# A four-block network kernel on one core: written-out instruction orders around two stage boundaries

**Trace summary.** The page is one execution under the profiler, slowest core; times in us unless marked ns, Lnnn a source line. Parts: engine busy times, 40 slices in busy tenths (PEclk is TensorE's granted clock), DMA queues, the critical chain, the costliest instruction groups (busy, mean ns, idle before and its releaser), DMA issues.

```text
span 1985.5 us, 30949 instructions
## 1 busy us (share of the span) xinstructions
PE 1805.3 (91%) x11218; PEld 1593.6 (80%) x11218; DVE 1495.1 (75%) x3879; ACT 1072.4 (54%) x1749; POOL 664.8 (33%) x953
## 2 busy tenths in 40 slices
PE   5889896999999999999929997789999499999996
PEld 4677775888888888888829997678898489999995
DVE  6666636799999999999847896389999556666663
ACT  3546443556656666656626663455655155555552
POOL 3333310122443333443442443124453512332332
PEclk8989998999999999999959999899999699999998
DMA  5535422012211222110133331333422322222210
GB/s 173 187 135 186 145 100 102 22 65 78 73 63 59 70 77 79 59 56 32 61 119 99 125 120 40 115 102 92 139 85 71 97 67 78 92 78 77 79 52 14
DMA packets 132607, 176.90 MB, mean 89 GB/s; under 512 B 11486, under 2 KB 115813, under 8 KB 132328
## 3 DMA queue, kind: packets, MB, share of 16 engines
q1 hardware_dynamic: 121704, 159.87, 25.1%
q0 software_dynamic: 10752, 15.06, 2.2%
HBM read 113.25 MB, written 76.51 MB: 96 GB/s over the span
## 4 chain that ended last, share of the span: by engine, by line
PE 80%; DVE 9%; DMA 4%; issue 3%; ACT 2%; POOL 2%; SPq 1%; POOLq 0%; DVEq 0%; ACTq 0%
PE ps L371 72%; PE ps L395 4%; PE ps L672 2%; DMA xa<-in_x 2%; DVE bst L1334 1%; PE ps L661 1%; POOL d_p L2108 1%; DVE f1l L1406 1%; SPq L2249 1%; DVE kl L1359 1%; DMA stage<-in_w 0%; DVE row_l L1413 0%; DVE hl L1422 0%; DMA stage<-in_W2T 0%; DMA pay<-d_p 0%
## 5 line engine op out<-in xcount | busy, mean ns | idle before, releaser
L371 PE MATMUL ps<-wslotA,fh 128*128 128x256 f32 x1792 | 329.1, 284 | 0.2
L1543 DVE TENSOR_TENSOR fl<-fF,fh 128x512 fp32r<-128x512 f32 x320 | 217.3, 684 | 104.3 <-ACT fF L1023 103.5
L371 PEld LDWEIGHTS ps<-wslotA,fh 128*128 128x128 f32 x1792 | 282.9, 191 | 6.0 <-DVE fl L1543 0.9
L371 PE MATMUL ps<-wslotA,fl 128*128 128x256 f32 x896 | 253.5, 283 | 0.0
L2103 POOL TENSOR_TENSOR smalls<-smalls,powers 128x4 f32<-128x4 f32 x88 | 27.5, 312 | 584.3 <-DVE smalls L1337 584.2
L2108 POOL DMA_INDIRECT d_p<-pay,sut x128 | 153.1, 1196 | 103.3 <-issue 51.7
L371 PE MATMUL ps<-x2h,wslotA 128*128 128x512 f32 x512 | 172.1, 397 | 0.2 <-DVE x2l L1359 0.2
L371 PEld LDWEIGHTS ps<-wslotA,fl 128*128 128x128 f32 x896 | 171.4, 191 | 0.0
L1022 ACT ACTIVATE fh<-ps,b1e 128x512 fp32r<-128x512 f32 x128 | 88.3, 690 | 147.5 <-PE ps L371 145.1
L371 PE MATMUL ps<-wslotB,fh 128*128 128x256 f32 x768 | 139.8, 283 | 0.0
L371 PE MATMUL ps<-eh,wslotB 128*128 128x512 f32 x384 | 127.4, 398 | 4.1 <-DVE el L1727 4.1
(11 more groups left out here) (345 smaller groups left out, 5088.3 us busy)
## 6 DMA issues: line engine op xcount, KB each, us to landing
stage<-in_w SPq DMA_DIRECT2D x16, 1024.0 KB, 5.5
d_p<-pay SPq DMA_DIRECT2D x24, 528.0 KB, 5.4
pay<-d_p SPq DMA_DIRECT2D x24, 528.0 KB, 3.8
d_x<-df SPq DMA_DIRECT2D x16, 516.0 KB, 3.6
xA<-d_x SPq DMA_DIRECT2D x16, 516.0 KB, 3.8
xa<-in_x SPq DMA_DIRECT2D x16, 512.0 KB, 6.4
d_h<-hh SPq DMA_DIRECT2D x16, 512.0 KB, 4.1
d_h<-hl SPq DMA_DIRECT2D x16, 512.0 KB, 2.8
```

Of the source, the lines that this page charges most:

```text
L371: return pe.matmul(o, a, b, start=start, stop=stop, skip_group_check=True)
L1543: ve.tensor_tensor(fl[n % 2][:, half(k)], fF[n % 2][:, half(k)], f32(fh[n % 2][:, half(k)]), ALU.subtract).then_inc(S["low"], 1)
```

**Starting point.**

- profiled execution: 1987.31 us, span 1985.5 us
- busy share: TensorE, its weight loads, VectorE, ScalarE, GpSimd: 91%, 80%, 75%, 54%, 33%
- TensorE busy 0 to 30 us, 30 to 250 us: 12.0, 193.7 us
- TensorE busy 290 to 340 us (the first pass ends, the main pass starts): 32.4 of 50 us
- TensorE busy 400 to 800 us (main pass): 400.0 of 400 us
- TensorE busy 990 to 1040 us (the main pass ends, the experts start): 14.6 of 50 us, granted clock 0.50 from 1000 to 1040 us
- GpSimd's `row_l<-kn,row_h`, 128x512: 32 of 1.62 us, 51.2 us in all
- VectorE's `f1l<-hf,f1h`, 128x512, up to 290 us: 32 of 0.93 us

**Task.**

```python
# block 1: windowed attention + memory + feed-forward
scores = einsum('bsh,bswh->bsw', x, k_win) / 16        # a window of 17 tokens
x1 = LN(x + softmax(scores) @ k_win)
kn = kv / norm(kv);  kp = kn @ Wi.T + bi               # every token (and 10 slots)
hdd = silu(silu(kp @ Wl1.T + bl1) @ Wl2.T + bl2)
pred = hdd @ mem_W.T + mem_b
grad_W = 2 / (n * m) * (pred - kp).T @ hdd             # a sum over ALL tokens
W_new = (1 - fgate) * mem_W + lrate * grad_W
mo = (hdd @ W_new.T + mem_b) @ Wo.T + bo               # needs the whole sum first
gate = sigmoid(concat([x1, mo]) @ Wg.T + bg)
x2 = LN(x1 + gate * x1 + (1 - gate) * mo)
x3 = LN(x2 + silu(x2 @ W1.T + b1) @ W2.T + b2)
# block 2: top-1 routing over 8 experts, a rank in each by a running sum over tokens
top1 = argmax(LN(x) @ gate_weight.T);  dispatch[top1, rank] += token
h = gelu(einsum('ech,ehi->eci', dispatch, wi));  eo = einsum('eci,eih->ech', h, wo)
# block 3: linear attention.  block 4: a second 8-expert layer.
```

**Patch.** The steady loops of both passes stay (steps 0 to 10 of the first, 1 to 13 of the main), slightly reordered; what stood in their first and last steps is now written out call by call, on all engines. In it group 0's normalization, turning, scores and attention, and the turning of group 1, stand among the last groups of the first pass. The keys' low parts, 32 GpSimd operations of 128x512, become 16 of VectorE on 128x1024 (and ScalarE's high copies likewise), GpSimd's root operations of the first pass no longer stand behind them, and the first pass's rows are asked for four groups ahead and not three.

```diff
+        row_h2 = [wa(f"row_h2{i}", 4 * i, R, 2048) for i in range(2)]
+        row_l2 = [wa(f"row_l2{i}", 4 * i + 2, R, 2048) for i in range(2)]
...
@@ tensor
-            for s in range(-1, G + 2):
...
+            for s in range(0, 11):
...
+            router_weights()
+            h1(11)
+            gram(9)
+            t1(12)
+            htok(10)
+            h2(11)
+            gram(10)
+            x_t(0)
+            h1(12)
+            t1(13)
+            scores(0)
...
+            htok(14)
+            h2(15)
+            attend(0, 0)
+            attend(0, 1)
+            htok(15)
+            gram(14)
+            memory(1)
+            gram(15)
+            scores(1)
+            memory(2)
+            x1_t(0)
+            x_t(2)
+            memory(3)
+            attend(1, 0)
+            attend(1, 1)
+            memory(4)
+            memory(5)
+            memory(6)
+            scores(2)
+            gates(0, 0)
+            gates(0, 1)
+            x1_t(1)
+            x_t(3)
+            gates(1, 0)
+            attend(2, 0)
+            attend(2, 1)
+            gates(1, 1)
+            x2_t(0)
...
+            for s in range(1, 14):
...
+            w2(15, 1)
+            ff_in(15, 3, 0)
+            ff_in(15, 3, 1)
+            prefix(0, 12)
+            t_t(0, 13)
+            w2(15, 2)
+            w2(15, 3)
+            logits(0, 13, tT, gwT)
+            t_t(0, 14)
+            logits(0, 14, tT, gwT)
+            prefix(0, 13)
+            prefix(0, 14)
+            t_t(0, 15)
+            logits(0, 15, tT, gwT)
+            prefix(0, 15)
@@ vector
+            def row_kn_low(g):
+                ve.wait_ge(S["ka"], g + 1)
+                ve.tensor_tensor(v3(row_l2[g % 2], 4, 512)[:, :, 256:512], xv(kn[g % 3]),
+                                 f32(v3(row_h2[g % 2], 4, 512)[:, :, 256:512]), ALU.subtract).then_inc(S["kb"], 1)
...
+            new_x(0, 15)
+            stats_5th(0, 15)
+            route2(0, 14)
+            weights_low(2, 0)
+            route1(0, 15)
+            weights_low(2, 1)
+            route2(0, 15)
+            weights_low(3, 0)
+            weights_low(3, 1)
@@ gpsimd
-            def row_kn(g):
-                for k in range(2):
-                    po.wait_ge(S["ka"], 2 * g + k + 1)
-                    po.tensor_tensor(v3(row_l[g % 2][k], 2, 512)[:, :, 256:512], xv(kn[g % 3])[:, 2 * k:2 * k + 2, :],
-                                     f32(v3(row_h[g % 2][k], 2, 512)[:, :, 256:512]), ALU.subtract).then_inc(S["kb"], 1)
@@ sync
-            for s in range(G + 1):
-                if s + 3 < G:
-                    first_x(s + 3)
+            first_x(3)
+            for s in range(G):
+                if s + 4 < G:
+                    first_x(s + 4)
...
             load_h(0)
+            store_h(G - 1)
+            load_h(1)
             load_xr(0)
...
+            weights(3)
+            load_pay(0)
+            store_df(G - 2)
+            load_pay(1)
+            store_df(G - 1)
             weights(4)
```

More of the change, by code:

```diff
@@ L228, in build @@
         hl = [wb("hl0", 1), wb("hl1", 3)]
[L229 to L230 removed]
+        row_h2 = [wa(f"row_h2{i}", 4 * i, R, 2048) for i in range(2)]
+        row_l2 = [wa(f"row_l2{i}", 4 * i + 2, R, 2048) for i in range(2)]
+        row_h = [[t[:, k * 1024:k * 1024 + 1024] for k in range(2)] for t in row_h2]
+        row_l = [[t[:, k * 1024:k * 1024 + 1024] for k in range(2)] for t in row_l2]
         sl_x, sl_kt = tile("sl_x", 9), tile("sl_kt", 10)
@@ L754, in tensor_program @@
                     memory_slots(SLOT_STEPS.index(s))
[L755 to L761, removed]
-                    h2(s)
[L763 to L767, removed]
+                if s in GROUPS:
+                    h2(s)
+            router_weights()
[9 more added lines that the diff above has]
+            scores(0)
+            htok(11)
+            h2(12)
+            h1(13)
+            gram(11)
+            t1(14)
+            htok(12)
+            h2(13)
+            h1(14)
+            memory(0)
+            gram(12)
+            t1(15)
+            htok(13)
+            h2(14)
+            h1(15)
+            x_t(1)
+            gram(13)
+            htok(14)
[26 more added lines that the diff above has]
+            x2_t(0)
+            scores(3)
+            ff_in(0, 0, 0)
+            ff_in(0, 0, 1)
+            ff_in(0, 1, 0)
+            ff_in(0, 1, 1)
+            ff_in(0, 2, 0)
+            ff_in(0, 2, 1)
+            w2(0, 0)
+            ff_in(0, 3, 0)
+            ff_in(0, 3, 1)
+            w2(0, 1)
+            w2(0, 2)
+            x1_t(2)
+            x2_t(1)
+            w2(0, 3)
+            for s in range(1, 14):
                 if s in GROUPS:
@@ L806, in tensor_program @@
                     scores(s + 3)
-                if s == -3:
-                    memory(3)
                 if s + 2 in GROUPS:
                     x1_t(s + 2)
+            ff_in(14, 0, 0)
+            ff_in(14, 0, 1)
+            ff_in(14, 1, 0)
+            ff_in(14, 1, 1)
+            gates(15, 0)
+            gates(15, 1)
+            w2(14, 0)
+            ff_in(14, 2, 0)
+            ff_in(14, 2, 1)
+            ff_in(14, 3, 0)
+            w2(14, 1)
+            ff_in(14, 3, 1)
+            logits(0, 12, tT, gwT)
+            w2(14, 2)
+            x2_t(15)
+            w2(14, 3)
+            ff_in(15, 0, 0)
+            ff_in(15, 0, 1)
+            ff_in(15, 1, 0)
+            ff_in(15, 1, 1)
+            ff_in(15, 2, 0)
+            w2(15, 0)
+            ff_in(15, 2, 1)
+            w2(15, 1)
[13 more added lines that the diff above has]
+            prefix(0, 15)
             for n in range(-1, E):
@@ L928, in row_h_part, with silu1 @@
                     copy(v3(row_h[g % 2][k], 2, 512)[:, :, 0:256], v3(ps[:, half(k)], 2, 256)).then_inc(S["rh"], 1)
-            def silu1(g):
+            def silu1(g, oc):
                 u = ring.of("H1", g)
-                if g == 0:
+                if oc == 0 and g == 0:
                     b = ring.of("B1P")
                     act.wait_ge(b.free, b.before + 1)
-                else:
+                elif oc == 0:
                     act.wait_ge(S["fl"], 2 * g)
                     act.wait_ge(S["h2"], 2 * g)
[L938 to L942, removed]
+                act.wait_ge(S["h1"], 2 * g + oc + 1)
+                act.activation(hf1[:, half(oc)], u.ap[:, half(oc)], ACT.Silu, bias=b1p[:, oc:oc + 1])
+                t = act.activation(f1h[:, half(oc)], u.ap[:, half(oc)], ACT.Silu, bias=b1p[:, oc:oc + 1])
+                t.then_inc(u.free if oc else S["si1"], 1)
             def silu2(g):
@@ L1161, in scalar_program @@
             prepare()
-            for s in range(-1, G + 1):
-                if 0 <= s - 1:
-                    row_kn(s - 1)
[L1165 to L1171, removed]
+            k_high(0)
+            for s in range(0, 11):
+                if s in GROUPS:
+                    silu1(s, 0)
+                    silu1(s, 1)
+                if s - 1 in GROUPS:
+                    row_h_part(s - 1)
+                if s + 1 in GROUPS:
+                    k_high(s + 1)
+                if s - 1 in GROUPS:
+                    row_kn(s - 1)
+                if s in GROUPS:
                     silu2(s)
+                    silu2_high(s)
                 if s == 2:
@@ L1178, in scalar_program @@
                     memory_slots(4)
-                if s == G - 3:
-                    memory(0)
-            for s in range(-3, len(GROUPS) + 3):
+            silu1(11, 0)
+            row_kn(10)
+            x_norm(0)
+            silu1(11, 1)
+            row_kn(11)
+            row_h_part(10)
+            k_high(12)
+            memory(0)
+            silu2(11)
+            silu2_high(11)
+            x_turned(0)
+            silu1(12, 0)
+            silu1(12, 1)
+            k_high(13)
+            row_h_part(11)
+            row_kn(12)
+            silu1(13, 0)
+            silu2(12)
+            silu2_high(12)
+            silu1(13, 1)
+            x_norm(1)
+            row_kn(13)
+            k_high(14)
+            row_h_part(12)
+            silu2(13)
+            silu1(14, 0)
+            silu2_high(13)
+            x_norm(2)
+            silu1(14, 1)
+            exponent(0)
+            k_high(15)
+            row_kn(14)
+            row_h_part(13)
+            silu2(14)
+            silu1(15, 0)
+            silu1(15, 1)
+            silu2_high(14)
+            x_turned(1)
+            row_kn(15)
+            row_h_part(14)
+            silu2(15)
+            silu2_high(15)
+            row_h_part(15)
+            weights_high(0, 0)
+            x_norm(3)
+            memory(1)
+            exponent(1)
+            x1_high(0)
+            x_turned(2)
+            memory(2)
+            weights_high(0, 1, False)
+            memory(3)
+            memory(4)
+            exponent(2)
+            weights_high(1, 0)
+            weights_high(1, 1, False)
+            x1_high(1)
+            x_turned(3)
```

(290 more changed lines are left out.)

95 lines of the change are left out of this document (31 added, 64 removed).

**Outcome.** Faster: a run takes 2.4% less time than it did.

The changed kernel takes 1939.24 us (median of four runs, 1938.52 to 1939.59), the kernel before 1986.61 us: a ratio of 0.9763, 95% interval 0.9745 to 0.9781, or 47.4 us less.

What follows compares the result with a forecast made beforehand. TensorE was taken to bound the kernel, with gains only in its gaps: 10 (first pass end) + 6 (inside it) + 7 (main pass end) + 3 (clock) = 26 us, so 1987 - 26 = 1961 us, range 1940 to 1979 us.

Steps and rivals of the forecast that it cites:

- 6 us were forecast: Inside the first pass: earlier loads and GpSimd doing only roots take about 6 of 15.7 us of TensorE waits for keys.
- booked 3 us for this: Whole kernel: shorter gaps leave TensorE less time at half clock, 3 us gained.
- VectorE would carry 20 us more for nothing: First pass: 16 new VectorE subtractions, 20 us, booked at no cost as VectorE is busy only about two thirds.
- the strongest way to the other side: First pass: VectorE becomes the limit, 20 us of subtractions delay `f1l` and `kl`, about 1995 us; slower given 0.06.
- the term too small, 17 us for 10 us: First pass end: group 0's attention among the last groups mostly removes waits of 6.9 and 8.0 us; 10 us gained.
- The 5 us held back for a busier VectorE: First pass end: only 10 of 14.9 us counted, since VectorE does memory arithmetic and two groups' attention in one stretch.
- 7 us and 3 us of clock were forecast: Main pass end: 2 us from weight subtractions, 5 us from moved transposes and logits; 3 us from less half-clock time kernel-wide.
- booked as 2 us won: Main pass end: two weight subtractions of 2.35 us ahead of the last routing move partly behind it, 2 us gained.

**Why the prediction missed.**

The forecast said 26 us less and 47.4 us were measured. Its direction was right, its sum about half of the truth, and each of its terms was off:

**The main cause lies inside the first pass: 30 us, where 6 us were forecast.** With the earlier requests for rows, the keys' subtraction on VectorE and the new order of the steps put into the kernel before, and nothing else, it took 1956.0 us, 30.2 us less. Two things held that pass, one behind the other. VectorE takes its calls in order, the statistics of the coming rows stood first in a step, and the rows had been asked for so late that VectorE waited 54.2 us for them between 30 and 250 us. And on TensorE, the small matmuls for the 10 slot tokens took a PSUM unit at a place in the order from which it came round, in the ring of three units, to the next group's first matmuls. ScalarE and VectorE empty it only behind the second silu, which needs the matmuls just ahead of those, so three times TensorE stood still for 2.6 to 3.2 us. With the slot calls moved behind the sum over tokens, the unit goes to a turn that has 12 large matmuls ahead of it, and the longest such wait is 0.35 us. Each alone paid little: rows asked a group earlier gave 11.3 us, the slot calls moved behind the sum gave 5.1 us. Rows and keys together gave 11.0 us, and with the slot calls moved as well 31.2 us (1955.0 us). What one released, the other held back, so the two together are worth more than the sum of what each gave (31.2 for 11.0 + 5.1 us). Of this surplus of 15 us some 3 us aren't of the first pass: with rows and keys alone the memory arithmetic behind the pass ran in the profiled execution at a mean granted clock of 0.63 and took 9.2 us, with the slot calls moved as well it ran at 1.00 and took 6.0 us. Up to that arithmetic, in one profiled execution of each, the gains are 16.9 and 8.6 us alone and 33.8 us together.

**The step that failed** was to take the pass's gain from the waits that the trace puts down to VectorE's `kl` and `kn` before TensorE: 8.5 us for `kl` and 7.2 us for the normalized keys, of which 6 us were booked as the whole gain of the pass, where 30 us were measured. Of the 7.2 us, 5.3 us are one wait at 20 us, before the first turn, and it stays (4.9 us in the changed kernel). The waits for the slot tokens (3.2, 2.9 and 2.6 us between 60 and 180 us) were not looked at, since the change does not speak of them, but its new order does move them. And a wait of TensorE costs more than its length: with rows and keys changed TensorE ran 530 matmuls between 60 and 180 us at a mean granted clock of 0.96, and 605 at 1.00 with the slot calls moved. Those 75 matmuls are about 15 us of work (an estimate: 55 of 128x512 at 0.23 us from one start to the next, the others at some 0.11 us), where the waits that went are 9 us; the clock is about 5 us (0.04 of 120 us). The trace shows the two levels beside each other in the kernel before: right behind a wait of 3.2 us the matmuls of 128x512 start 0.43 us apart, elsewhere in the pass 0.23 us (1.2 and 2.4 GHz). The Trainium skill says under "TensorE: Matmul & The Clock Gate", Part 1, that the array falls back to 1.2 GHz when it idles and regains 2.4 GHz after sustained work; the traces agree in the levels. The forecast had booked 3 us for this, and only for the long gap behind the main pass.

**That VectorE would carry 20 us more for nothing held only in company.** The keys' low parts on VectorE alone made the kernel 7.1 us slower (1993.3 us). By its profiled execution the pass itself ended only 1.8 us later, while VectorE's wait for rows grew from 54.2 to 64.1 us; 3.2 us more came from the memory arithmetic behind the pass at the lower clock. With the rows asked earlier the keys cost nothing (11.0 us less with, 11.3 us without). The forecast had named a slower VectorE chain as the strongest way to the other side; what the runs show of it is small. GpSimd's release did speed `f1l` up, from 0.93 to 0.70 us, but this did not come out in the time. The Trainium skill, "GPSIMD Engine Reference", section 1, says that GpSimd's way to SBUF is shared with VectorE's operations of two SBUF inputs; the duration of `f1l`, which is one, agrees.

**The crossing to the main pass: the mechanism was right, the term too small, 17 us for 10 us.** The waits of 6.9 and 8.0 us for the first two groups' attention are both gone, none came back in their place (0.8 us of waiting is left between 240 and 350 us), and the smaller ones for the memory arithmetic (2.0, 1.4 and 0.8 us) went or shrank too. The 5 us held back for a busier VectorE were not needed. But the new crossing costs a wait of 6.7 us that wasn't foreseen, at 195 us in the first pass: ScalarE takes its calls in order and stands at a weight that has not landed. The 17 us are net of it. The size comes from two kernels: 1956.0 us with the old crossing, 1938.7 us with the new one, both with the old end of the main pass.

**The end of the main pass: nothing, where 7 us and 3 us of clock were forecast.** With this part alone put back the kernel took 1938.7 us, for 1939.2 us. TensorE's last sum did end 5.9 us earlier, since transposes and logits of earlier groups moved behind it. But what follows is a chain that starts from that sum and now shares its engines with that work, and it grew from 44.9 to 49.8 us. GpSimd shows it. Its timeline in the changed kernel, with VectorE's split of the expert weights (start, duration, engine, line, operation):

```profile
958.61 1.21 DVE L1733 TENSOR_TENSOR wslotB<-stage,wslotB 128x1024 fp32r<-128x1024 f32 x1
958.63 1.25 POOL L2469 TENSOR_TENSOR s5t<-s5t 128x4 f32<-128x4 f32 x1
...
963.35 1.22 DVE L1733 TENSOR_TENSOR wslotB<-stage,wslotB 128x1024 fp32r<-128x1024 f32 x1
...
963.38 1.24 POOL L2483 TENSOR_TENSOR s5t<-s5t,powers 128x4 f32<-128x4 f32 x1
```

and the same two GpSimd operations in the kernel before, where no such split ran:

```profile
1012.23 0.20 POOL L2138 TENSOR_TENSOR s5t<-s5t 128x4 f32<-128x4 f32 x1
...
1015.92 0.20 POOL L2152 TENSOR_TENSOR s5t<-s5t,powers 128x4 f32<-128x4 f32 x1
```

Moving the weights' split behind the last routing, which had been booked as 2 us won, put two of its pieces onto GpSimd's root operations of the last group, each of which took 1.24 or 1.25 us for 0.20 us: 2.1 us lost on the chain. From the last group's addition to the last scatter's issue it is 34.7 us for 31.4 us before. Most of the other 1.2 us is one issue of the last scatter, at 971.3 us, that took 1.9 us for mostly 1.0 us, beside a third piece of the split; that the split caused it is not shown. The remaining share of the growth, among it a store and four ScalarE operations for group 15 ahead of the first expert's tokens, was read from the trace. None of these costs was tried by itself; shown by a run is only that the written-out end as a whole brings nothing.

**What stays open.** The stage of the experts is 1.8 us longer in the changed kernel than with the old main-pass end (948.1 and 946.3 us from its first matmul to the end of the span); why was not tried. The slot move was not tried with the earlier rows alone, without the keys. Each kernel's trace is of one execution, so whether the lower clock in the memory arithmetic belongs to a kernel or to an execution is open too.

**What to carry to other kernels.**

Engines that take their calls in order can hold the same stage one behind the other, so a part tried alone may show a fraction of what it is worth (5.1 us alone and 20 us on top of the others here); try the parts together before one is dropped, and count a wait of TensorE with the matmuls at half clock behind it. Where PSUM units go round in a ring, follow each unit that small work takes to the call that gets it next, and place the work so that large matmuls stand between its last need and that call. Put a load's first use late in a step, not first. Work moved behind the last matmul of a stage is only free if it keeps off the engines of the chain that starts there.

**What the runs showed of the hardware.**

Two small GpSimd operations on 128x4 elements took 0.20 us with no large VectorE operation beside them and 1.24 to 1.25 us when they started with a VectorE subtraction of 128x1024 from two SBUF tiles (1.21 and 1.22 us): they ended within 0.1 us of it. The other way round, VectorE's `f1l` took 0.93 us on average in the kernel before, where 8 of its 32 ran beside one of GpSimd's subtractions of 128x512 (1.37 to 1.77 us each, the others 0.70 us on average), 1.12 us with the rows asked earlier, where 17 did, and 0.69 us in the changed kernel, where GpSimd has none.

The same 20 matmuls of the memory arithmetic, from the first `gs,qa` to `qb,qa`, took 6.0 us at a granted clock of 1.00 and 9.2 us at a mean of 0.63, depending on the kernel, with the same wait of 1.97 us just ahead of them.
